# A state-space scan in three channel blocks at once, seeded by a leading column

### What is the reference?

```python
def _L0_conv_ref(x, ...):                    # x: 8 x 384 x 32 x 32, after a group norm
    t = layernorm(tokens(x)) * ln_w + ln_b   # L = 1024 tokens
    xm, z = jnp.split(t @ in_proj_w.T, 2, axis=-1)        # 768 channels each
    xc = silu(causal_conv3(xm) + conv_b)
    dt, Bm, Cm = jnp.split(xc @ x_proj_w.T, [24, 40], axis=-1)   # 16 states
    dt = softplus(dt @ dt_proj_w.T + dt_proj_b)
    dA = jnp.exp(jnp.einsum('bld,dn->bldn', dt, A))
    dBu = jnp.einsum('bld,bln->bldn', dt * xc, Bm)

    def step(hst, inp):
        dA_t, dBu_t, C_t = inp
        hst = dA_t * hst + dBu_t
        return (hst, jnp.einsum('bdn,bn->bd', hst, C_t))
    _, ys = jax.lax.scan(step, h0, (dA, dBu, Cm))
    y = (ys + xc * D) * silu(z)
    return gelu(y @ out_proj_w.T @ mlp_w1.T + mlp_b1) @ mlp_w2.T + mlp_b2
# x + layer 0; then x + layer 1: a mixture of 4 experts, 2 chosen for each token
```

### What was edited?

In parts two and three one scan goes over the three blocks of a slot. Every block is laid out as one leading column and 384 more; the decay of the leading column is zero, and its input is the value left by the last part, which GpSimd copies there ahead of its product. So the state is set anew at the start of each block. The scan has 1,155 columns and no initial value read from a tile. The decays of a slot are in one of two buffers, one in SBUF and one over three PSUM banks, where there were three buffers of one bank each; the ring of inputs and that of results are wider by the leading columns. Part one is scanned as before, two blocks at a time. B's rows are kept as one run for each part, in DRAM and in SBUF, and part two's rows wait for less of part one. At the start the two ln vectors are loaded ahead of the input weights, the other small tensors behind; two unused matmuls are gone; the weight scaling and bias products stand at other places. The strings of turns of all five engines are new (not shown). What the kernel computes is the same.

```diff
 BIAS = (0, 2, 4, KD, 2 * KD)
-BIAS_AFTER = {("MU", 0): (0,), ("VAR", 0): (1, 2), ("DT", G3 - 1): (3,)}
+BIAS_AFTER = {("GN", 0): (0,), ("MU", 0): (1,), ("VAR", 0): (2,), ("DT", G3 - 1): (3,)}
 HH = KH // 2
 NDA = 3
+NDT = 2
 NHT = 3
...
 
-JOINED = (2, 1, 1)
+JOINED = (2, 3, 3)
 V_SLOTS = (4, 3, 3)
...
         self.joined = JOINED[n]
+        self.lead = 1 if n else 0
+        self.W = self.lead + self.T
 
...
 SCAN_ENDING = {m * SLOTS * G3 + t + ALL[m].joined - 1: S for S, (m, t) in enumerate(SCANS)}
-FIRSTS = [(u.n, k) for u in ALL if u.n and u.joined > 1 for k in range(SLOTS)]
-GROUPS_FIRST = [(n, k // NS) for n, k in FIRSTS if k % NS == 0]
+SECOND = len(range(0, SLOTS * G3, JOINED[0]))
 
...
     for u in ALL:
-        width = G3 * u.T
+        width = G3 * u.W
         for k in range(SLOTS):
...
             hit = [K for K in range(len(at))
-                   if at[K] < lo + width and lo < at[K] + G3 * ALL[K // SLOTS].T]
+                   if at[K] < lo + width and lo < at[K] + G3 * ALL[K // SLOTS].W]
             before.append(hit[-1] if hit else None)
...
         out_d = view(out)
-        b_d = nc.dram_tensor("b_rows", (NS, L), F32).ap()
+        b_d = nc.dram_tensor("b_rows", (1, NS * L), F32).ap()
         w_d = nc.dram_tensor("top_weights", (KTOP, NB, L), F32).ap()
...
         eps = keep("eps", [P, 2])
-        psum = [ctx.enter_context(nc.psum_tensor(f"bank{i}{tag}", [P, BANK], F32)) for i in range(8)]
+        wide = {NHT: NDA}
+        psum = []
+        while len(psum) < 8:
+            n = wide.get(len(psum), 1)
+            banks = ctx.enter_context(nc.psum_tensor(f"bank{len(psum)}{tag}", [P, n * BANK], F32))
+            psum += [banks[:, i * BANK:(i + 1) * BANK] for i in range(n)]
+            if n > 1:
+                trio = banks[:, :]
 
...
 
-        vv = keep("vv", [P, NVV * G3 * TM])
+        vv = keep("vv", [P, NVV * G3 * (TM + 1)])
         consts = Experts(a, big, vv)
...
         ct = sb("ct", [P, 2, CHM, NS])
-        bb = sb("bb", [P, NS, TM])
-        hh = sb("hh", [P, NHH * G3 * TM])
+        bb = sb("bb", [P, NS * TM])
+        hh = sb("hh", [P, NHH * G3 * (TM + 1)])
         hl = sb("hl", [P, NS, KD])
...
         szs = (sz, sz_odd)
-        ce, cr = sb("h_first_decay", [P, NS, KD]), sb("h_first", [P, NS, KD])
+        da_sb = sb("decays", [P, G3 * (TM + 1)])
 
...
                     eng.dma_start(group, a["group"]).then_inc(s_group, 16)
+            for tile, name in ((ln_w, "ln_w"), (ln_b, "ln_b")):
+                eng.dma_start(tile[:, :], a[name]).then_inc(s_ln, 16)
             eng.dma_start(w_raw[:, :, 0:DI], a["w_in"][:, :, 0:DI]).then_inc(s_in, 16)
...
                         between=lambda eng: unread(eng, 1, 2 * P))
-            unread(eng, 2, 2 * P)
 
...
             if u.n:
-                e_v.wait(eng, ALL[u.n - 1], NS + b - 1)
+                old = ALL[u.n - 1]
+                taken = -((bb_from(old) - bb_from(u) - b * u.T) // old.T)
+                if taken > 0:
+                    e_v.wait(eng, old, NS + taken - 1)
             if q == 0:
...
             e_bb[q].inc_by(eng.dma_start(
-                bb[:, a:b, 0:u.T],
-                b_d[None, a:b, u.cols].to_broadcast([P, b - a, u.T])))
+                bb[:, bb_from(u) + a * u.T:bb_from(u) + b * u.T],
+                b_d[0:1, NS * u.t0 + a * u.T:NS * u.t0 + b * u.T].to_broadcast(
+                    [P, (b - a) * u.T])))
+
+        def bb_from(u):
+
+            return NS * (TM - u.T)
+
+        def bb_of(u):
+
+            return bb[:, bb_from(u):bb_from(u) + NS * u.T].rearrange("p (n t) -> p n t", n=NS)
 
...
                     product = eng.tensor_tensor(vs_of(u, i, 1)[:, 0, :], wu[:, i, 0:u.T],
-                                                bb[:, 0, 0:u.T], ALU.mult)
+                                                bb_of(u)[:, 0, :], ALU.mult)
                     (product.then_inc(s_v0, 1) if i < G3 - 1 else e_v.inc_by(product))
...
             js = slice(G3 * g, G3 * g + G3)
-            product = eng.tensor_tensor(
-                vs_of(u, G3 * k, G3), wu[:, js, 0:u.T],
-                bb[:, n:n + 1, 0:u.T].to_broadcast([P, G3, u.T]), ALU.mult)
-            e_v.inc_by(product)
-            if (u.n, k) in FIRSTS:
-                if n == 0:
-                    t_ce.wait(eng, (u.n, g))
-                    eng.wait_ge(s_hl, K - SLOTS + NS)
-                    t_cr.inc_by(eng.tensor_tensor(cr[:, :, js], ce[:, :, js], hl[:, :, js],
-                                                  ALU.mult), (u.n, g))
-                    t_cr.wait(eng, (u.n, g))
-                e_v.wait(eng, u, k)
-                first = vs_of(u, G3 * k, G3)[:, :, 0]
-                t_first.inc_by(eng.tensor_tensor(first, first, cr[:, n, js], ALU.add), (u.n, k))
+            if u.n:
+                eng.wait_ge(s_hl, K - SLOTS + 1)
+                eng.tensor_copy(vs_of(u, G3 * k, G3)[:, :, 0], hl[:, n, js])
+            e_v.inc_by(eng.tensor_tensor(
+                vs_of(u, G3 * k, G3)[:, :, u.lead:], wu[:, js, 0:u.T],
+                bb_of(u)[:, n:n + 1, :].to_broadcast([P, G3, u.T]), ALU.mult))
 
...
 
-            at = V_AT[u.n * SLOTS + t // G3] + t % G3 * u.T
-            return vv[:, at:at + n * u.T].rearrange("p (j t) -> p j t", j=n)
+            at = V_AT[u.n * SLOTS + t // G3] + t % G3 * u.W
+            return vv[:, at:at + n * u.W].rearrange("p (j t) -> p j t", j=n)
 
...
 
-            at = H_AT[u.n * SLOTS + t // G3] + t % G3 * u.T
-            return hh[:, at:at + n * u.T].rearrange("p (j t) -> p j t", j=n)
+            at = H_AT[u.n * SLOTS + t // G3] + t % G3 * u.W
+            return hh[:, at:at + n * u.W].rearrange("p (j t) -> p j t", j=n)
+
+        def da_tile(S):
+
+            if S < SECOND:
+                return da[S % NDA][:, 0:2 * ALL[0].T]
+            u = ALL[SCANS[S][0]]
+            return (da_sb, trio)[(S - SECOND) % NDT][:, 0:G3 * u.W]
 
...
 
-            at = t % u.joined * u.T
-            return da[scan_no(u, t) % NDA][:, at:at + u.T]
+            S, i = scan_no(u, t), t % u.joined
+            if u.n == 0:
+                return da_tile(S)[:, i * u.T:(i + 1) * u.T]
+            return da_tile(S)[:, i * u.W + u.lead:(i + 1) * u.W]
 
...
                 eng.wait_ge(s_neg, 2)
-            if u.joined > 1 and S - scan_no(u, 0) < NDA:
+            if S < SECOND:
                 if S >= NDA:
                     scan_done(eng, S - NDA)
-                starts = da[S % NDA][:, u.T:u.joined * u.T].rearrange(
-                    "p (j t) -> p j t", j=u.joined - 1)[:, :, 0]
-                eng.activation(starts, eps[:, 0:1].to_broadcast([P, u.joined - 1]), ACT.Copy,
+                if S < NDA:
+                    starts = da_tile(S)[:, u.T:u.T + 1]
+                    eng.activation(starts, eps[:, 0:1], ACT.Copy, scale=0.0)
+            elif S < SECOND + NDT:
+                if S > SECOND:
+                    scan_done(eng, SECOND - 1)
+                eng.activation(da_tile(S).rearrange("p (i t) -> p i t", i=G3)[:, :, 0], eps[:, 0:1].to_broadcast([P, G3]), ACT.Copy,
                                scale=0.0)
+            else:
+                scan_done(eng, S - NDT)
             for i in range(u.joined):
...
                 e_dt.wait(eng, u, holds("DT", j))
-                if (u.n, k) in FIRSTS:
-                    if (u.n, g) != GROUPS_FIRST[0]:
-                        t_cr.wait(eng, GROUPS_FIRST[GROUPS_FIRST.index((u.n, g)) - 1])
-                    done = eng.activation(ce[:, :, j], a_neg[:, j, :], ACT.Exp,
-                                          scale=dt[:, j, 0:1])
-                    if i == G3 - 1:
-                        t_ce.inc_by(done, (u.n, g))
-            S = scan_no(u, t)
-            if t % u.joined == 0 and S >= NDA:
-                scan_done(eng, S - NDA)
-            whole = 0 if t % u.joined == 0 else 1
-            e_da.inc_by(eng.activation(da_of(u, t)[:, whole:], dt[:, j, whole:u.T], ACT.Exp,
+            whole = 1 if u.n == 0 and t % u.joined else 0
+            e_da.inc_by(eng.activation(da_of(u, t)[:, whole:u.T], dt[:, j, whole:u.T], ACT.Exp,
                                        scale=a_neg[:, j, n:n + 1]))
...
             scanned(eng, u, G3 * k + G3 - 1)
-            eng.activation(hl[:, n, G3 * g:G3 * g + G3], hh_of(u, G3 * k, G3)[:, :, u.T - 1],
+            eng.activation(hl[:, n, G3 * g:G3 * g + G3], hh_of(u, G3 * k, G3)[:, :, u.W - 1],
                            ACT.Copy).then_inc(s_hl, 1)
...
                 elif begins == G3 * k or K == 0:
-                    if (u.n, k) in FIRSTS:
-                        t_first.wait(eng, (u.n, k))
-                    else:
-                        e_v.wait(eng, u, k)
-
+                    e_v.wait(eng, u, k)
 
...
                         t_ht.wait(eng, (over // SLOTS, over % SLOTS, ALL[over // SLOTS].ch - 1))
-                    kept = max(K - SLOTS + 1 if u.joined == 1 else 0,
-                               over + 1 if over is not None and over < (NU - 1) * SLOTS else 0)
```

(55 more changed lines are left out.)

### What does the profiler show before the change?

One profiled execution on the slowest core, in us unless ns is written; L12 is line 12 of the kernel. 1 busy time (PEld: TensorE's weight loads), 2 busy tenths in 40 slices (PEclk: granted clock), 3 DMA queues, 4 the chain that ended last, 5 costly groups with the idle time before them and its releaser, 6 DMA issues. The chain is left out here.

```text
span 609.5 us, 7521 instructions; the slowest of 8 cores (601.3 to 609.5 us)
## 1 busy us (share of the span) xinstructions
PE 514.7 (84%) x2383; PEld 371.3 (61%) x2383; DVE 475.3 (78%) x712; ACT 402.1 (66%) x764; POOL 326.3 (54%) x211
## 2 busy tenths in 40 slices
PE   4995889955778889789689768888799799999997
PEld 2873665633646555558556535555469777878785
DVE  4535898888899997998999998999833557595932
ACT  0486899996687888996677987855244736534430
POOL 0006577799798876888899998699500000000000
PEclk9896999995699999999989997999899999999999
DMA  8406100414400000037420101110179200200101
GB/s 214 153 19 74 47 0 1 81 52 64 119 1 26 27 26 3 26 103 167 102 83 1 52 27 26 53 52 27 31 219 324 97 0 1 72 0 2 52 1 56
DMA packets 18502, 37.82 MB, mean 62 GB/s; under 512 B 3005, under 2 KB 11005, under 8 KB 18070
## 3 DMA queue, kind: packets, MB, share of 16 engines
q1 hardware_dynamic: 17302, 32.38, 20.8%
q10 hardware_dynamic: 1152, 4.87, 2.4%
HBM read 35.60 MB, written 1.65 MB: 61 GB/s over the span
## 5 line engine op out<-in xcount | busy, mean ns | idle before, releaser
L769 POOL TENSOR_TENSOR vv<-big,bb 128x1152 f32<-128x1152 f32 (+1 forms) x95 | 223.8, 2363 | 7.1 <-DMA bb<-b_rows 5.0
L879 DVE TENSOR_TENSOR_SCAN hh<-bank,hl,vv 128x384 f32<-128x384 f32 x192 | 188.7, 1003 | 8.8 <-ACT bank L840 6.1
L840 ACT ACTIVATE bank<-big,a_neg 128x384 f32<-128x384 f32 (+2 forms) x288 | 149.7, 540 | 51.5 <-DVE hh L879 51.2
L970 PE MATMUL bank<-ident,hh 128*128 128x128 f32 x768 | 132.2, 296 | 50.3 <-DVE hh L879 44.2
L970 PEld LDWEIGHTS bank<-ident,hh 128*128 128x128 f32 x768 | 96.3, 150 | 109.0 <-DVE hh L879 63.8
L948 DVE SCALAR_TENSOR_TENSOR yy<-bank,ct,yy 128x384 f32<-128x384 f32 x162 | 97.2, 601 | 14.8 <-PE bank L970 14.7
L935 POOL TENSOR_TENSOR yy<-yy,big 128x384 f32<-128x384 f32 x60 | 59.9, 998 | 40.4 <-ACT big L922 40.4
L879 DVE TENSOR_TENSOR_SCAN hh<-bank,vv 128x512 f32<-128x512 f32 x48 | 57.6, 1211 | 3.2 <-ACT bank L840 2.0
L1147 PE MATMUL bank<-big,wring 128*128 128x256 f32 (+1 forms) x144 | 46.6, 451 | 2.3 <-DVE xc L1321 1.1
L922 ACT ACTIVATE big<-bank,ct 128x384 f32<-128x384 f32 x76 | 42.9, 565 | 5.3 <-PE bank L970 5.3
L1176 PE MATMUL bank<-hid,wring 128*128 128x256 f32 (+1 forms) x144 | 44.3, 445 | 0.6 <-DVE xn L1186 0.4
(11 more groups left out here) (208 smaller groups left out, 854.3 us busy)
## 6 DMA issues: line engine op xcount, KB each, us to landing
wring<-in_w_m SPq DMA_DIRECT2D x24, 384.0 KB, 3.2
bb<-b_rows SPq DMA_DIRECT2D x6, 768.0 KB, 7.7
w_raw<-in_w_m SPq DMA_DIRECT2D x12, 384.0 KB, 5.6
big<-in_w_in SPq DMA_DIRECT2D x2, 1152.0 KB, 11.3
big<-in_w1e ACTq DMA_DIRECT2D x1, 2304.0 KB, 20.0
big<-in_w2e ACTq DMA_DIRECT2D x1, 2304.0 KB, 25.5
xn<-in_x SPq DMA_DIRECT2D x3, 512.0 KB, 7.4
bb<-b_rows SPq DMA_DIRECT2D x3, 512.0 KB, 12.4
```

The lines of the kernel that those rows point to most:

```text
L769: product = eng.tensor_tensor(vs_of(u, G3 * k, G3), wu[:, js, 0:u.T], bb[:, n:n + 1, 0:u.T].to_broadcast([P, G3, u.T]), ALU.mult)
L840: e_da.inc_by(eng.activation(da_of(u, t)[:, whole:], dt[:, j, whole:u.T], ACT.Exp, scale=a_neg[:, j, n:n + 1]))
L879: e_scan.inc_by(eng.tensor_tensor_scan(hh[:, ht0:ht0 + width], da[scan_no(u, t) % NDA][:, 0:width], vv[:, vt0:vt0 + width], first, ALU.mul ...
L970: ins = eng.transpose(ht_of(key)[:, i * P:(i + 1) * P], hh_of(u, G3 * k + i, 1)[:, 0, c * P:(c + 1) * P], ident[:, :])
```

### What were the times without the change?

| what | value |
|---|---|
| time, median of 3 | 621.22 us |
| the profiled execution: its time, and its span | 611.35 us, 609.5 us (slowest core) |
| busy of the span: PE, DVE, ACT, POOL | 84%, 78%, 66%, 54% |
| part one's scans begin | 48.0 us |
| parts two's and three's: first and last scan begin | 155.1 us, 435.0 us |
| mean granted clock of TensorE on that core | 0.938 |

### Faster or slower?

Change in run time: +6.7%.

The kernel after takes 660.54 us (median of 6 runs, 658.78 to 672.95) beside 625.11 us before (6 runs, 617.05 to 645.95). In some runs the cores of a die are granted a lower clock and the time is some per cent longer, so the ratio, 1.0668 with a 95% interval of 1.062 to 1.0716, is of the runs without this. The kernel after is slower by 6.7%, where 606 us were forecast. The profiled execution's span is 658.9 us, beside 609.5.

What follows compares the result with a forecast made beforehand. The prediction had VectorE set the scan stage's pace before and GpSimd limit it after. From 621.2 us it took 13 for the stage and 2 for earlier loads: 606 us, range 595 to 617.

Steps and rivals of the forecast that it cites:

- ScalarE keeps its work: Parts two and three: ScalarE, with two buffers of three blocks in place of three of one, runs further ahead; no size given.
- scan of 2.25 to 2.6 us: VectorE, parts two and three: one 1,155-column scan replaces three taking 2.8 us, saving 0.2 to 0.5 us a state.
- copy of 0.1 to 0.18 us: GpSimd, parts two and three: the added copy of three values lengthens each state's work by 0.1 to 0.18 us.
- 3.67 us a slot on GpSimd: Parts two and three: GpSimd's product, addition and new copy need about 3.67 us a state, making it the limit.
- 13 us: Parts two and three: the stage's saving, from VectorE's likeliest 19 us, not all of which arrives because GpSimd becomes the limit.
- 15 us forecast for the whole kernel: Whole kernel: 13 us saved in parts two and three plus 2 us from earlier loads.
- 2 us for earlier loads: Start of part two and kernel start: earlier loads of B's rows and the ln vectors save 2 us.
- After the last scan both kernels need the same: After the scan stage: the time after 437 us is untouched by the change.
- whole slots are handed over late: Parts two and three: GpSimd waits in bursts, engines run in lockstep, stage 281 us or more, kernel 623; no separate chance.

### Why was the prediction wrong?

**The main cause.** The change makes VectorE scan all three channel blocks of a slot at once and gives these wide scans two decay buffers, one in PSUM and one in SBUF. The scan's other input, GpSimd's product, is in SBUF as well. A scan with both inputs in SBUF can't run beside GpSimd's operations, which read SBUF: whichever comes second waits for the other's end. In the kernel after, 32 scans from SBUF took 3,670 ns in the mean and 32 of the same width from PSUM 2,555 ns; GpSimd's additions rose from 999 to 1,475 ns, and its new copies of three values took 613 ns. In one run every wide scan but the first read the same slot's decays in PSUM, while ScalarE went on making all of them, into SBUF, and all waits and turns were kept. Then the scans took 2,555 ns, the additions 1,005 and the copies 192 ns, and the kernel took 613.6 us instead of 660.5 (625.1 before). With both buffers in SBUF it took 729 us. In the kernel before, with nothing changed but one of its three decay buffers put in SBUF, 64 of the scans of 384 columns took 1,779 ns instead of 1,002, and the kernel 39 us more (lowest run against lowest).

**How it adds up.** Parts two and three took 327.2 us with the SBUF buffer and 269.0 us without its reads, a difference of 58 us. On VectorE the 32 long scans hold 32 x 1.115 = 36 us, and another 27.6 us (1.9 with the PSUM reads) are idle time before scans, 19 times, each time until 0.1 us after GpSimd had finished a product. On GpSimd, additions, copies and products hold 60 x 0.470 + 64 x 0.421 + 64 x 0.101 = 62 us of waiting, and GpSimd has little slack: it was busy for all 45 us from 355 to 400 us. So an engine that was already close behind VectorE became the limit, with its own waits in its way. TensorE's granted clock was lower as well (0.69 to 0.92 in this stage); what that adds by itself wasn't separated.

**By the Trainium skill.** "SBUF — State Buffer", in "Who interferes with whom", states that a VectorE instruction with two SBUF inputs contends with a GpSimd instruction that reads SBUF, that the second to issue blocks until the first is over, and that one with at most one SBUF input, outside certain faster modes, doesn't contend. The traces agree: 3,670 against 2,555 ns, and a scan recorded from 458.33 us that ends 2.43 us after GpSimd's product, which had begun at 457.90. All of GpSimd's operations here read SBUF and write it too, so no run separates the two.

**The step that failed.** The prediction said that ScalarE keeps its work with two larger buffers in place of three small ones and runs further ahead, and gave all 64 wide scans one price, with no term for a clash between VectorE and GpSimd. It counted how many decay buffers there were and didn't ask where they were, though the change puts one in SBUF where all had been in PSUM. Every priced scan had its decays in PSUM. Its scan of 2.25 to 2.6 us was then right for one half of the scans (2.56) and wrong for the other (3.67); its copy of 0.1 to 0.18 us was about right with nothing in the way (0.19) and wrong here (0.61). Its 3.67 us a slot on GpSimd became 4.8 us in a steady stretch: from 358.97 to 368.58 us, 9.61 us went by for two slots.

**What held.** The prediction had VectorE bound the stage before the change and GpSimd after it, at 3.67 us a slot, so that little of the wide scan's gain arrives. With the scans reading PSUM, GpSimd was busy for all 45 us from 310 to 355 us, and near the end its products began 3.67 us apart. The stage was forecast to save 13 us and saved 280.9 - 269.0 = 12 us. That the two are so close is in part luck: the sum had no term for the start of part three, where GpSimd then stood idle 9.3 us for a dense operation of VectorE (0.8 us before). Which of the new turns makes it wait wasn't tried. Of the 15 us forecast for the whole kernel, 8 arrived (lowest runs 605.4 and 613.3 us).

**The start and the end.** The prediction gave 2 us for earlier loads. Part one's scans do begin earlier, at 45.2 instead of 48.0 us, but part two's begin at 157.5 instead of 155.1 us, so part one took 5 us longer and the gain was gone. What lengthened part one among its new turns wasn't tried. After the last scan both kernels need the same (173.5 and 174.2 us), as predicted.

**The other side as it was named.** The prediction's way to a slower kernel was that whole slots are handed over late, with 623 us. That is a real cost, but not this one: with a single buffer in PSUM, so that ScalarE can fill it only between two scans, the kernel took 689 us although its scans took 2,559 ns and its copies 190 ns. With two buffers, their hand-over kept and the scans reading PSUM it took 613.6 us, so at two buffers the hand-over isn't the trouble.

### What carries over to other kernels?

When a buffer moves between PSUM and SBUF, count again the SBUF inputs of every VectorE instruction that reads it; here the second one cost nothing where the scan came first (2,550 ns) and up to 2.5 us where GpSimd did (5,060 ns). Price the combination of inputs that the new code has, and if no row has it, give it a case of its own in the range. An experiment that moves a buffer should keep the number of buffers: the single PSUM buffer removed the clash, and the kernel was slower still (689 us). In a profile, look for one shape with two mean durations by the home of an input, and for unchanged GpSimd operations that have become longer.

### What did the runs show of the hardware?

- The waits lie inside the recorded durations. A copy of three values was recorded at 2.46 us beside a scan, and at 0.18 us otherwise; idle time before GpSimd's copies was 0.1 us in all. Views of waits and of idle time say little of such a conflict: they show only what follows from it, as VectorE's 27.6 us before scans, and those without naming GpSimd. An engine can look 100% busy while it stands still.
- A scan of 1,155 columns from PSUM and SBUF takes 2,555 ns, and one of 512 columns 1,211 ns: 643 columns more for 1,344 ns, 2.09 ns a column. One third of a wide scan's time, 852 ns, is 0.15 us less than a scan of 384 columns (1,002 ns).
- TensorE's granted clock was lower where the stage stalled. The mean of each core was 0.874 to 0.923 of full speed, 0.938 to 0.952 before and 0.928 to 0.951 with the scans reading PSUM. From 310 to 355 us it was 0.69, a mean between the levels of 1.2 and 2.4 GHz, with TensorE busy 34.47 of 45 us. In parts two and three TensorE waited 49.1 us for scans to end, up to 4.7 us at a time, and 20.7 us with the PSUM reads.
